# The Mamba stage rebuilt, with its skip term D·x on TensorE through diagonal matrices

## What was changed

The stage is rewritten on all engines; the router changes with it, the other stages do not. The skip term becomes, for each block of 128 channels, a product of the transposed x block with a diagonal matrix, accumulated in the bank that receives `y_diag`. The dt values are computed in two batches (tiles 0 to 3, tiles 4 to 15) instead of once per step. The cumulated decays are written to DRAM and read back as a broadcast of 512 KB per tile; GpSimd masks it, and ScalarE makes L with one exponential per head. The convolution accumulates in PSUM. SiLU is ScalarE's own function. Both layer norms' scaling moves to ScalarE. The hardware loop is unrolled, and the expert weights are loaded in four parts between the broadcasts. L has two buffers, and M is made in place.

```diff
+        BATCH = ((0, 4), (4, NT))
+        skip, d_chan = sb("skip", [P, KI, P]), sb("d_chan", [P, KI])
...
-            for k in range(2):
-                if k:
-                    pe.wait_ge(S_done, after(g + 1))
-                last = pe.matmul(b[3 + k][:, :], tri_gt[:, :], dA_tri[t][:, 4 * k:4 * k + 4, :].rearrange("p h t -> p (h t)"),
-                                 start=True, stop=True)
...
+            for k in range(KI):
+                pe.matmul(b[3][:, k * P:(k + 1) * P], xc[s % 2][:, k, t * P:(t + 1) * P], skip[:, k, :], start=True, stop=False)
+                for hd in (2 * k, 2 * k + 1):
+                    last = pe.matmul(b[3][:, hd * DH:(hd + 1) * DH], L[t][:, hd, :], xdt[:, hd * DH:(hd + 1) * DH],
+                                     start=False, stop=hd % 2 == 1)
...
-            for k in range(2):
-                i = act.activation(L[:, 4 * k:4 * k + 4, :].rearrange("p h t -> p (h t)"), b[3 + k][:, :], ACT.Exp)
+            for hd in range(NH):
+                i = act.activation(L[t][:, hd, :], csb[t][:, hd * P:(hd + 1) * P], ACT.Exp,
+                                   bias=less[:, g * NH + hd:g * NH + hd + 1])
...
+            act.activation(xc[s % 2][:, blk:blk + 2, :].rearrange("p j t -> p (j t)"), xbc_bank[g][:, :], ACT.Silu).then_inc(
+                xc_done, 1)
...
-                    v.scalar_tensor_tensor(out=h[:, blk, :], in0=xpre[:, blk, tap:tap + ST], scalar=conv_w[:, blk, tap:tap + 1],
-                                           in1=h[:, blk, :], op0=ALU.mult, op1=ALU.add).then_inc(conv_step, 1)
+                    v.scalar_tensor_tensor(out=bank[:, j, :], in0=xpre[:, blk, tap:tap + ST], scalar=conv_w[:, blk, tap:tap + 1],
+                                           in1=bank[:, j, :], op0=ALU.mult, op1=ALU.add).then_inc(conv_step, 1)
...
+            for k in range(KI):
+                v.tensor_scalar(skip[:, k, :], ident[:, :], d_chan[:, k:k + 1], None, ALU.mult).then_inc(par_done, 1)
...
-                g_.tensor_tensor(dA_tri[t][:, :, :], tri_le[:, :].unsqueeze(1).to_broadcast([P, NH, P]),
-                                 heads(dA[:, t * NH:(t + 1) * NH], P), ALU.mult).then_inc(tri_done, 1)
+            g_.affine_select(out=csb[t], in_=csb[t], compare_op=ALU.is_ge, fill=-1e30, base=0, pattern=[[0, NH], [1, P]],
+                             channel_multiplier=-1).then_inc(mask_done, 1)
...
-            g_.tensor_tensor(y[:, :], y[:, :], xD[:, :], ALU.add).then_inc(y3_done, 1)
...
-            g_.tensor_tensor(byhead(xD[:, :]), byhead(xt[:, :]), heads(d_skip[:, :], DH), ALU.mult).then_inc(
-                xD_done, 1)
...
+            sp.dma_start(csb[g % 2], c["csd"][head_cols(g), :].rearrange("h t -> (h t)").partition_broadcast(P)).then_inc(
+                csb_in[g % 2], 16)
...
+                load_expert_part(sp, 1)
+                sp_cs_out(sp, 0)
+                sp_csb(sp, 0)
+                sp_csb(sp, 1)
+                zero_slots(sp)
+                sp_csb(sp, 2)
+                sp_csb(sp, 3)
+                load_expert_part(sp, 2)
```

More of the change, by code:

```diff
@@ L163, in router_stage @@
     is_last = lambda s: isinstance(s, int) and s == NS - 1
-    rows = lambda s: last_rows if is_last(s) else xs
+    rows = rows_of or (lambda s: last_rows if is_last(s) else xs)
     sb = m.sb
@@ L204, in pe_R3, with act_R0 @@
         pe.matmul(rank_bank[:, 0:2 * E], ones[:, :], flat(r["cum"][:, :, :]), start=False, stop=True).then_inc(rank_ps, 1)
+    def act_R0(act, s):
+        act.wait_ge(nmr_done, after(s + 1))
+        rows_free(act, s)
+        for t in range(2):
+            act.activation(rows(s)[:, t, :], x[:, 2 * s + t, :], ACT.Identity, scale=rstd[:, t, :],
+                           bias=nmr[:, t:t + 1]).then_inc(xs_done, 1)
     def act_R1(act, s):
@@ L389, in mamba_phase @@
         norm_w = sb("norm_w", [P, KI])
[L390 to L395, removed]
+        dt_bias, neg_a = sb("dt_bias", [P, NH]), sb("neg_a", [P, NH])
+        stats, mv = sb("stats", [P, NT, 6]), sb("mv", [P, NT, 2])
@@ L396, in mamba_phase @@
+        veps, rstd, nmr = sb("veps", [P, NT]), sb("rstd", [P, NT]), sb("nmr", [P, NT])
+        xn = [sb(f"xn{q}", [P, 2, D]) for q in range(2)]
+        xnT = sb("xnT", [P, KD, TOKENS])
         xpre = sb("xpre", [P, CB, TAPS - 1 + ST])
-        h, th = sb("h", [P, CB, ST]), sb("th", [P, 2, 2, ST])
         xc_both = sb("xc", [P, 2, CB, ST])
         xc = [xc_both[:, q, :, :] for q in range(2)]
-        dtw = sb("dtw", [P, 8, 2 * NH])
-        dt = [sb(f"dt{q}", [P, 2 * NH]) for q in range(2)]
@@ L402, in mamba_phase @@
[L402 to L408, removed]
+        early = w["down"][:, E - 3, :, :].rearrange("p k d -> p (k d)")
+        dtw = early[:, 0:72 * NH].rearrange("p (i n) -> p i n", i=6)
@@ new lines, in mamba_phase @@
+        dt, dA = sb("dt", [P, NT * NH]), early[:, 72 * NH:84 * NH]
+        sums, grown = sb("sums", [P, 3, NT * NH]), sb("grown", [P, 3, NT * NH])
+        less = sb("less", [P, NT * NH])
+        csT = [early[0:(t1 - t0) * NH, 84 * NH + k * P:84 * NH + (k + 1) * P] for k, (t0, t1) in enumerate(BATCH)]
+        csb_both = w["down"][:, E - 2:, :, :].rearrange("p a k d -> p a (k d)")
+        csb = [csb_both[:, q, :] for q in range(2)]
+        cs, decay, fade, total = sums[:, 0, :], grown[:, 0, :], grown[:, 1, :], grown[:, 2, :]
@@ L409, in mamba_phase @@
+        L = [sb(f"L{q}", [P, NH, P]) for q in range(2)]
+        bt = sb("bt", [P, P])
+        xt, xdt, xw = (sb(n, [P, DI]) for n in ("xt", "xdt", "xw"))
+        skip, d_chan = sb("skip", [P, KI, P]), sb("d_chan", [P, KI])
         state = sb("state", [P, DI])
-        zs, y, yg = (sb(n, [P, DI]) for n in ("zs", "y", "yg"))
+        sz = [sb(f"sz{q}", [P, DI]) for q in range(2)]
+        y, yg = sb("y", [P, DI]), sb("yg", [P, DI])
         squares = sb("squares", [P, DI], mybir.dt.bfloat16)
@@ L493, in pe_xbc @@
                 for k in range(KD):
-                    last = pe.matmul(bank[:, j * ST:(j + 1) * ST], winT[:, k, col:col + P], xnT[q][:, k, :],
+                    last = pe.matmul(bank[:, j * ST:(j + 1) * ST], winT[:, k, col:col + P], xnT[:, k, s * ST:(s + 1) * ST],
                                      start=(k == 0), stop=(k == KD - 1))
             last.then_inc(xbc_ps, 1)
[L498 to L503, removed]
-            last.then_inc(dt_ps, 1)
@@ L506, in pe_small, with pe_dt @@
[L506 to L512, removed]
+        xbc_bank = (b[1], b[2], b[4])
+        def pe_dt(pe, k):
+            t0, t1 = BATCH[k]
+            pe.wait_ge(xnT_done, after(t1 // 2))
+            for t in range(t0, t1):
+                for kd in range(KD):
+                    last = pe.matmul(chain_bank[k][:, (t - t0) * NH:(t - t0 + 1) * NH], xnT[:, kd, t * P:(t + 1) * P],
+                                     winT[:, kd, DT0:DPROJ], start=(kd == 0), stop=(kd == KD - 1))
+            last.then_inc(dt_ps, 1)
@@ new lines, in pe_cums, with pe_csT @@
+        def pe_cums(pe, k):
+            n = n_cols(k)
+            pe.wait_ge(dt_step, at(k, NDT))
+            if k:
+                pe.wait_ge(x_done, after(1))
+            for i, tri in enumerate((tri_le, tri_gt, ones)):
+                last = pe.matmul(chain_bank[k][:, (1 + i) * n:(2 + i) * n], tri[:, :], dA[:, 0:n], start=True, stop=True)
+            last.then_inc(sums_ps, 1)
+        def pe_csT(pe, k):
+            pe.wait_ge(less_done, after(k + 1))
+            pe.transpose(chain_bank[k][0:n_cols(k), 384:512], cs[:, batch_cols(k)], ident[:, :]).then_inc(csT_ps, 1)
@@ L533, in pe_yoff @@
+            pe.wait_ge(ygT_done, after(g - 1))
+            pe.transpose(b[6][:, 0:P], xc[s % 2][:, KI, t * P:(t + 1) * P], ident[:, :])
+            pe.matmul(b[6][:, P:2 * P], xc[s % 2][:, KI, t * P:(t + 1) * P], xc[s % 2][:, KI + 1, t * P:(t + 1) * P],
+                      start=True, stop=True).then_inc(cb_ps, 1)
+        def pe_yoff(pe, s, t):
             g = 2 * s + t
@@ L535, in pe_yoff, with pe_z @@
             pe.wait_ge(S_done, after(g + 1))
-            pe.wait_ge(y1_done, after(g))
-            pe.matmul(b[7][:, :], xc[q][:, KI + 1, t * P:(t + 1) * P], state[:, :], start=True,
+            pe.matmul(b[7][:, :], xc[s % 2][:, KI + 1, t * P:(t + 1) * P], state[:, :], start=True,
                       stop=True).then_inc(yoff_ps, 1)
[L540 to L548, removed]
+        def pe_z(pe, s, t):
             g = 2 * s + t
@@ L560, in pe_sums, with pe_st @@
             pe.wait_ge(xdt_done, after(g + 1))
[L561 to L563 removed]
+            pe.wait_ge(y2_done, after(g))
+            for k in range(KI):
[3 more added lines that the diff above has]
+                                     start=False, stop=hd % 2 == 1)
             last.then_inc(yd_ps, 1)
+        def pe_st(pe, s, t):
+            g = 2 * s + t
             pe.wait_ge(xw_done, after(g + 1))
             pe.wait_ge(bt_done, after(g + 1))
[L567 removed]
+            pe.wait_ge(y1_done, after(g + 1))
```

(338 more changed lines are left out.)

428 lines of the change are left out of this document (191 added, 237 removed).

## The computation

```python
zxbcdt = u @ W_in.T                      # z 512, xBC 768, dt 8
xBC = silu(causal_conv4(xBC, conv_w) + conv_b)
x, Bm, Cm = split(xBC)                   # 8 heads x 64, state 128, state 128
dt = softplus(dt + dt_bias); A = -exp(A_log)
dA_cs = cumsum(dt * A)                   # inside a chunk
L = exp(where(i >= j, dA_cs[i] - dA_cs[j], -inf))
y_diag = ((Cm @ Bm.T) * L * dt) @ x
states = (exp(dA_cs[-1] - dA_cs) * dt * Bm).T @ x
y_off  = Cm @ prev_state * exp(dA_cs)    # prev_state = state * exp(dA_cs[-1]) + states
y = y_diag + y_off + Dp * x              # Dp * x is the skip term
yg = y * silu(z); yg = yg * rsqrt(mean(yg * yg) + eps)
out = (yg * norm_w) @ W_out.T
```

## The kernel as it stood

| what | before |
|---|---|
| time, median of 3 runs | 995.05 us |
| span of the profiled execution | 988.8 us |
| that execution's own time | among the three runs, 991.69 to 995.85 us |
| busy over the span: PE, DVE, ACT, POOL | 780.5, 523.0, 318.8, 317.1 us |
| first and last state update of the Mamba stage (start) | 60.0 and 339.9 us |

### Profiler output for the unedited kernel

The page is one execution under the profiler, slowest core; times in us unless marked ns, Lnnn a source line. Parts: engine busy times, 40 slices in busy tenths (PEclk is TensorE's granted clock), DMA queues, the critical chain, the costliest instruction groups (busy, mean ns, idle before and its releaser), DMA issues. The chain is left out here.

```text
span 988.8 us, 13380 instructions
## 1 busy us (share of the span) xinstructions
PE 780.5 (79%) x3250; PEld 558.3 (56%) x3251; DVE 523.0 (53%) x1262; ACT 318.8 (32%) x667; POOL 317.1 (32%) x457
## 2 busy tenths in 40 slices
PE   3688889798898835999964389889898773999980
PEld 2465566465665522666643278778787662666650
DVE  1778898878988540222213446767775533222212
ACT  1344344342342210222223354355643431222210
POOL 2353574565655522300002334533452211000006
PEclk8698798897897857999986689999999896999995
DMA  6970000000000026111110000000000002111115
GB/s 185 354 265 1 1 12 1 11 11 0 11 12 1 12 72 174 43 47 42 42 37 22 11 11 11 22 12 21 11 22 12 11 11 70 42 42 42 42 48 170
DMA packets 46111, 48.70 MB, mean 49 GB/s; under 512 B 10792, under 2 KB 39088, under 8 KB 46064
## 3 DMA queue, kind: packets, MB, share of 16 engines
q1 hardware_dynamic: 31056, 30.84, 9.9%
q0 software_dynamic: 3168, 8.65, 2.8%
q10 hardware_dynamic: 11840, 8.68, 2.8%
HBM read 31.00 MB, written 17.17 MB: 49 GB/s over the span
## 5 line engine op out<-in xcount | busy, mean ns | idle before, releaser
L1273 DVE TENSOR_TENSOR f_h<-f_sg,f_b 128x512 f32<-128x512 f32 x42 | 28.9, 688 | 138.9 <-PE f_b L1232 138.9
L1467 PE MATMUL gb<-g_x1nT,g_up_W 128*128 128x256 f32 x384 | 89.2, 390 | 6.0 <-ACT g_x1nT L1563 6.0
L1232 PE MATMUL f_b<-gate,f_xT 128*128 x168 | 85.7, 634 | 3.4 <-issue 2.2
L824 DVE SCALAR_TENSOR_TENSOR h<-xpre,conv_w,h 128x256 f32<-128x256 f32 x144 | 82.4, 639 | 9.7 <-ACT h L679 9.6
L1467 PEld LDWEIGHTS gb<-g_x1nT,g_up_W 128*128 128x128 f32 x384 | 73.6, 195 | 17.9 <-ACT g_x1nT L1563 5.9
L1247 PE MATMUL f_b<-down,f_hT 128*128 x336 | 81.3, 385 | 2.3 <-DVE f_hT L1275 1.9
L1232 PE MATMUL f_b<-up,f_xT 128*128 x168 | 79.5, 596 | 0.0
L1275 DVE COPY f_hT<-f_b 128x512 f32<-128x512 f32 x42 | 29.0, 692 | 77.0 <-PE f_b L1239 77.0
L1247 PEld LDWEIGHTS f_b<-down,f_hT 128*128 128x128 f32 x336 | 61.6, 194 | 10.1 <-issue 3.2
L528 PE MATMUL mb<-dA_tri,tri_gt 128*128 128x512 f32 x64 | 45.8, 855 | 20.1 <-DVE y L905 11.2
L1965 POOL DMA_INDIRECT gx<-slots_out,pos_i x16 | 15.2, 951 | 141.5 <-DMA slots_out<-f_y 136.9
(11 more groups left out here) (322 smaller groups left out, 1633.7 us busy)
## 6 DMA issues: line engine op xcount, KB each, us to landing
f_xin<-slots_in SPq DMA_DIRECT2D x46, 128.0 KB, 2.0
slots_out<-f_y ACTq DMA_DIRECT2D x42, 128.0 KB, 1.7
gate<-in_L_ffn_gate_w_dram SPq DMA_DIRECT2D x1, 4096.0 KB, 23.5
up<-in_L_ffn_up_w_dram SPq DMA_DIRECT2D x1, 4096.0 KB, 30.0
down<-in_L_ffn_down_w_dram SPq DMA_DIRECT2D x1, 4096.0 KB, 33.4
slots_out<-zeros SPq DMA_DIRECT2D x1, 3200.0 KB, 11.8
x<-in_L_attn_a_u_dram ACTq DMA_DIRECT2D x4, 512.0 KB, 10.1
out_dram<-x SPq DMA_DIRECT2D x8, 256.0 KB
```

What stands on the lines that cost most here:

```text
L824: v.scalar_tensor_tensor(out=h[:, blk, :], in0=xpre[:, blk, tap:tap + ST], scalar=conv_w[:, blk, tap:tap + 1], in1=h[:, blk, :], op0=ALU.m ...
L1232: last = pe.matmul(bank[:, :], xT[:, k, :], w[name][:, bass.ds(ex, 1), k, :].rearrange("p a f -> p (a f)"), start=(k == 0), stop=(k == KD ...
L1273: v.tensor_tensor(h[:, :], sg[:, :], b[2][:, :], ALU.mult).then_inc(h_done, 1)
L1467: last = pe.matmul(up_banks[f % 3][:, half * ST:(half + 1) * ST], w[name][:, k, f * P:(f + 1) * P], x1nT[:, k, :], start=(k == 0), stop=(k ...
```

## On the chip

New time over old: 1.0677, so slower.

The rebuilt kernel takes 1060.29 us, the median of four runs (1059.69 to 1065.43), against 993.37 us for the kernel before, timed beside it: a ratio of 1.0677, with a 95% interval of 1.0635 to 1.0718. It was forecast 33 us faster and is 67 us slower.

A forecast was written before the change was run, and what follows sets the result against it. The prediction took TensorE as the limit once VectorE no longer bound: 995 us, less 40 saved over about 7.5 steps, plus 8 for a later start, makes 963; it predicted 962 us, range 932 to 992.

The forecast's parts named there:

- VectorE and TensorE bind together before; VectorE stops binding.: Mamba stage: of 36 us VectorE is busy 31.6 and TensorE 31.4; after the change only TensorE limits.
- the 4 that could be had: VectorE's convolution: 11.4 us a step against 7.4 undisturbed; some of those 4 us expected back with less GpSimd work.
- TensorE's work becomes 31.3 us a step.: TensorE in the Mamba stage: 34.2 us a step, less 5.7 for decay products, plus 2.8 for skip passes.
- The skip passes: TensorE's 16 added passes of 128x128 a step, at 0.18 us each, 2.8 us a step.
- Some waits between engines stay, so I take 34 us: Mamba step after the change: 31.3 us of TensorE work, taken as 34 us to allow for remaining waits.
- 5.3 us saved in each of 7.5 steps, 40 us.: Mamba stage: a step falls from 39.3 to 34 us, over about 7.5 steps.
- The 39.3 us taken for a step before: Mamba stage before the change: time from one state update to the one two tiles later.
- The start comes 8 us later, by the way of the decays through DRAM.: Stage start: first decays pass through DRAM behind 4 MB of expert weights, then GpSimd's mask; 8 us lost.
- The other side: Broadcast, mask, eight exponentials in series; ScalarE sets the pace: step 39 to 40 us, about 1005 us; slower given 0.11.
- The skip term.: Moved from GpSimd to TensorE: adds 2.8 us a step there; GpSimd's saving counts only through VectorE.

## Review

### Why the prediction was wrong

| kernel | time | ratio to before | first to last state update | us a tile | granted clock, 100 to 300 us |
|---|---|---|---|---|---|
| before | 993.4 | 1 | 60.0 to 339.9 | 18.66 | 0.87 |
| rebuilt stage | 1060.3 | 1.0677 | 69.6 to 404.2 | 22.31 | 0.80 |
| rebuilt, `yg` transposes ahead of the C-B product | 1018.3 | 1.0216 | 70.2 to 360.2 | 19.33 | 0.87 |
| rebuilt, rank product later | 1016.0 | 1.022 | 69.4 to 360.0 | 19.37 | 0.85 |
| rebuilt, both of these | 976.4 | 0.9831 | 69.9 to 323.6 | 16.91 | 0.91 |
| rebuilt, skip term back on GpSimd | 1034.0 | 1.0413 | 64.6 to 381.3 | 21.11 | 0.80 |
| rebuilt, both orders and skip term back | 973.9 | 0.9815 | 64.9 to 317.5 | 16.84 | 0.88 |

**The main cause: the new order of work makes TensorE stand idle three times a step, 12.6 us in all, and it works at a lower granted clock behind these stretches.** A step is two tiles of 128 tokens. Twice a step, about 4 us each, the transposes of the gated output `yg` wait until VectorE has made the next tile's M (the decay matrix L times the product of C and B, called the C-B product), because the next tile's C-B product has been put into their PSUM bank before them and M reads it there. Once a step, 4.5 us, the router's rank product, which gives each token its place in its expert's list, waits for a chain of VectorE operations. That chain stands behind the residual update, which waits for TensorE's own output projection, and was moved behind a convolution group as well. With these two products alone put in another place on TensorE, and ScalarE's copies in the same order, the kernel takes 976.4 us instead of 1060.3, faster than before the change.

The prediction point by point:

- *VectorE and TensorE bind together before; VectorE stops binding.* Right. From 100 to 300 us VectorE's busy time went from 176.1 to 79.6 us. The convolution operations went from 636 to 481 ns, 2.8 us a step of the 4 that could be had.
- *TensorE's work becomes 31.3 us a step.* Nearly right: 146.7 us busy in 200, so 0.734 x 44.6 = 32.7 us in a step of two tiles, at a clock of 0.80. The skip passes were taken at 2.8 us a step and cost 4.4 (22.2 us in ten tiles), some of it at the lower clock; in the kernel with both orders changed they cost 3.4 (20.5 us in twelve tiles).
- *"Some waits between engines stay, so I take 34 us" a step.* This is the step that failed: 2.7 us were allowed for waits on top of 31.3 us of work. The mean step was 2 x 22.31 = 44.6 us, of which TensorE stood idle 11.9. The allowance was set without following the new order: which operation each fixed queue puts ahead of which, and which ones share a bank. The new code showed the wait on the bank: the transposes' wait for the next tile's M stood there as `M_done, after(min(g + 2, NT))`, and the C-B product was called ahead of the transposes, where the kernel before had it behind them. With the two orders changed the step is 2 x 16.91 = 33.8 us. That this meets the 34 us assumed is partly luck: it is 28.8 us of work, at a clock of 0.91, and 5.0 us of idle time.
- *5.3 us saved in each of 7.5 steps, 40 us.* Too much even without the waits. The 39.3 us taken for a step before was one step's; the mean over fifteen tiles is 2 x 18.66 = 37.3 us. Against 33.8 us that is 3.5 us a step, or 26 us. This, not the mechanism, is most of the gap between the 962 us forecast and the 976.4 us of the kernel without the waits.
- *The start comes 8 us later, by the way of the decays through DRAM.* The size was right: 9.6 us later, with GpSimd's first mask waiting 8.3 us for the broadcast. The cause was only part of it: with the skip term back on GpSimd that wait was as long (8.3 us), but the first update came 5.0 us earlier, so about half belongs to the skip term. Most of this half lies ahead of the mask: GpSimd's first operation on the layer norm started at 19.1 instead of 23.0 us once the load of the diagonal's parameter and the building of the matrices were gone.
- *The other side: the broadcast, the mask and the exponentials in series set the pace, 1005 us.* The side was right, the mechanism mostly not. From 100 to 300 us GpSimd's mask waited 1.6 us in all for a broadcast. The eight exponentials (2.45 us) do stand ahead of one of the three late inputs, but the kernel with both orders changed keeps them all, and the switches of ScalarE's tables too, and takes 976.4 us.
- *The skip term.* It is a side cost. Back on GpSimd it gave 26 us while TensorE stood idle three times a step, and no difference that can be told once the idle time was gone (0.9815 against 0.9831).

What stays open: why the skip passes cost nothing measurable in the faster order. Without them TensorE was still busy about 14.4 us a tile, the rank wait was longer (10.7 against 7.1 us) and the granted clock lower (0.88 against 0.91); these were not separated.

### What to carry to other kernels

When a stage is rewritten for engines with fixed orders, adding up busy time gives the floor only; walk the busiest engine's new order line by line, and for each wait ask what stands ahead of its releaser on the other engine. A PSUM bank that two operations share is a hidden order: put the operation whose input is ready first into the bank first, above all when the other's reader is at the end of a long chain. And where an engine's work per step is as forecast but the step is longer, look for a few equal idle stretches, and move one operation before blaming the operations that were added.

### What the runs showed of the hardware

**TensorE's clock behind an idle stretch.** In the rebuilt kernel two skip passes take 0.39 to 0.44 us in the stretch that starts at 219.9 us, and 0.74 to 0.77 us right behind the 4.54 us idle stretch (at 245.5 us); the state product takes 1.08 us in the one and 1.83 us in the other. The granted clock was 1.00 from 219.4 to 225.3 us, the higher of its two levels (2.4 GHz), and 0.53 from 245.0 to 250.7 us, near the lower one (1.2 GHz). With the rank product moved, the same passes behind the same projection take 0.38 to 0.44 us and the state product 1.08. So this idle stretch is paid twice, once while it lasts and once in the work behind it; behind the idle stretches of 3.86 and 4.18 us the clock was 0.74 over the next 10 us or so. That is how moving the rank product, with 4.5 us of idle a step in six steps, could give 44 us. The Trainium skill, "TensorE: Matmul & The Clock Gate", section "What's actually happening", says that the throttled state is the default and that activity releases it. The trace agrees, with the granted clock of 100 to 300 us at 0.80, 0.85, 0.87 and 0.91 in the rebuilt kernel, with the rank product later, with the transposes first, and with both.

**VectorE and GpSimd on shared operands.** Six convolution operations took 2.46 us when left alone and 5.32 us beside GpSimd before the change, where both tensors came from SBUF; afterwards, with one of them in PSUM, six took 2.41 to 2.45 us in all the places read, also beside GpSimd's mask (at 240.8 us), and no single one of the stage's 144 took over 0.49 us, against 2.22 before. GpSimd gained too: its product that makes `xw` went from 1.58 to 1.05 us, the state's decay from 1.33 to 1.04 us, at the same shape. The Trainium skill, "SBUF — State Buffer", section "🔬 SBUF: two separate sides", says that VectorE operations with two SBUF inputs and GpSimd operations that read SBUF take turns on one pair of ports, each for a whole instruction. These numbers agree. What this alone was worth was not timed by itself.

**ScalarE's tables.** A switch between exponential and SiLU took 1.28 us, twice a step, with the next operation starting 0.02 us behind it where its input was there.
